# A recommendation tower on eight cores: one iteration of the step loop handles one step from its rows to its scaled z

**Profile.** How to read it: one execution, slowest core, us unless ns; L and a number is a source line. 1 busy time by engine, 2 the same in 40 slices (tenths; PEclk the granted TensorE clock), 3 DMA queues, 4 the chain that set the end, 5 groups by cost and what they waited for, 6 DMA issues and landing times.

```text
span 142.4 us, 3017 instructions; the slowest of 8 cores (139.3 to 142.4 us)
## 1 busy us (share of the span) xinstructions
PE 94.8 (67%) x1218; PEld 77.4 (54%) x1218; DVE 69.3 (49%) x143; ACT 53.6 (38%) x133; POOL 94.7 (67%) x90
## 2 busy tenths in 40 slices
PE   0052382595755998399940000599999998999994
PEld 0042171583622993496740000348669887999992
DVE  1689806705879339524510000669889076061250
ACT  3014545133264168150862000047677174312222
POOL 0688777878888888888797879985786908200200
PEclk9999999999985579758996555559999999999999
DMA  4899229310501010111010101000000000000000
GB/s 108 187 306 297 47 33 313 95 28 19 165 14 30 14 28 9 28 23 26 11 32 16 21 18 18 0 0 5 0 5 0 5 5 0 7 7 0 0 0 0
DMA packets 4420, 6.83 MB, mean 48 GB/s; under 512 B 1267, under 2 KB 2294, under 8 KB 4406
## 3 DMA queue, kind: packets, MB, share of 16 engines
q1 hardware_dynamic: 2054, 4.50, 10.7%
q0 software_dynamic: 1664, 1.71, 6.2%
q10 hardware_dynamic: 688, 0.44, 1.0%
HBM read 6.64 MB, written 0.00 MB: 47 GB/s over the span
## 4 chain that ended last, share of the span: by engine, by line
POOL 50%; PE 30%; issue 12%; DVE 3%; DMA 2%; ACT 1%; POOLq 0%
POOL emb L302 38%; POOL wl_c L294 9%; PE z_ps L367 5%; PE form_ps L399 4%; PE top_ps L399 4%; PE gram_ps L378 2%; PE top_ps L419 2%; PE moved_ps L389 2%; DMA ids_sb<-in_ids 2%; PE z_ps L419 2%; PE u_ps L354 2%; POOL items L264 2%; POOL z_n L258 2%; PE u_ps L399 1%; PE end_ps L399 1%
## 5 line engine op out<-in xcount | busy, mean ns | idle before, releaser
L302 POOL DMA_INDIRECT emb<-in_table,idx x52 | 54.4, 1046 | 18.2 <-issue 14.5
L367 PE MATMUL z_ps<-u_sb,ws_z 128*128 128x512 f32 x32 | 18.9, 719 | 2.4 <-ACT u_sb L565 2.4
L817 DVE TENSOR_TENSOR z_n<-z_ps,z_rs 128x512 f32<-128x512 f32 x16 | 11.1, 691 | 19.1 <-POOL items L264 18.6
L378 PE MATMUL gram_ps<-items 128*32 128x32 f32 x512 | 7.1, 204 | 17.8 <-POOL items L264 17.5
L258 POOL TENSOR_TENSOR z_n<-z_n,late_sb 128x512 f32<-128x512 f32 x11 | 12.5, 1136 | 8.3 <-DVE z_n L817 8.3
L378 PEld LDWEIGHTS gram_ps<-items 128*32 128x32 f32 x512 | 6.1, 115 | 18.7 <-POOL items L264 17.9
L334 PE MATMUL form_ps<-front_sb,emb 128*128 128x128 f32 x26 | 6.4, 378 | 13.1 <-DMA emb<-in_table,idx 13.1
L334 PEld LDWEIGHTS form_ps<-front_sb,emb 128*128 128x128 f32 x26 | 4.2, 191 | 19.5 <-DMA emb<-in_table,idx 13.8
L354 PE MATMUL u_ps<-wsi_w,emb_s 128*128 128x192 f32 (+4 forms) x64 | 13.8, 374 | 0.4 <-DVE emb_s L800 0.4
L807 DVE TENSOR_REDUCE z_sum<-z_sq 128x16 f32<-128x512 f32 x16 | 10.5, 678 | 6.6 <-ACT z_sq L572 6.5
L264 POOL TENSOR_TENSOR items<-z_n,late_sb 128x512 f32<-128x512 f32 x11 | 13.0, 1179 | 0.9
(11 more groups left out here) (113 smaller groups left out, 165.0 us busy)
## 6 DMA issues: line engine op xcount, KB each, us to landing
wl<-in_wl_pairs SPq DMA_DIRECT2D x4, 512.0 KB, 11.6
w<-in_w_top SPq DMA_DIRECT2D x1, 1280.0 KB
emb<-in_table,idx POOLq DMA_INDIRECT x52, 2.5
w<-in_w_top SPq DMA_DIRECT2D x1, 512.0 KB
front_sb<-in_front SPq DMA_DIRECT2D x1, 503.0 KB, 6.4
dense<-in_dense_t ACTq DMA_DIRECT2D x1, 256.0 KB
wd<-in_wd_t ACTq DMA_DIRECT2D x1, 128.0 KB
ids_sb<-in_ids SPq DMA_DIRECT2D x1, 52.0 KB, 2.9
```

The source lines that it names most:

```text
L302: pool.indirect_dma_start(emb[:, t, j, h, :], None, table, bass.IndirectOffsetOnAxis(ap=idx[:, k:k + 1], axis=0)).then_inc(gathered[s], 16)
L367: pe.matmul(z, ws_z[:, h, :], u_sb[s % 2][h][:, :, :].rearrange("p b q -> p (b q)"), start=True, stop=True).then_inc(z_done, 1)
L378: last = pe.matmul(gram_ps[PR * q:PR * (q + 1), s % 2, g, :], items[:, c, 1:PR + 1], items[:, c, 0:PR], start=True, stop=True)
L817: dve.tensor_tensor(z_n[h][:, :, :], z_ps[h][:, :, :], z_rs[h][:, :].unsqueeze(2).to_broadcast([P, QB, PR]), ALU.mult).then_inc(z_read, 1)
```

**Starting point.**

- time, median of 3 runs: 144.68 us (144.47 to 149.9)
- time of the profiled execution: 144.23 us
- its span, slowest core (all cores): 142.4 us (139.3 to 142.4)
- busy: TensorE, VectorE, ScalarE, GpSimd: 94.8, 69.3, 53.6, 94.7 us
- last gather issued until: 86.5 us
- gathers: 52 of 1,046 ns mean, pauses: 8 of 1,645 ns mean: 54.4 and 13.2 us
- chain that ended last, by engine: GpSimd 50%, TensorE 30%, issue 12%, VectorE 3%
- ScalarE: copy of `emb_t`, of one stream of `u_sb`, square of one `z_ps`: 0.47, 0.59, 0.59 us
- VectorE: sum of one `z_sq`, scale of one `z_ps` to `z_n`: 0.68, 0.69 us
- GpSimd: one `weigh`, one `shift`: 1.14, 1.18 us

**Task.**

```python
e = stack([tbl_n[ids[:, n]] for n in range(26)], axis=1)        # 2048 x 26 x 64
x = layer_norm(dense_t @ Wd.T, gd, bd)                           # 2048 x 128
y = layer_norm(einsum('bnd,ed->bne', e, Ws), gs, bs)             # 26 -> 128 wide items
y = layer_norm(einsum('bne,pn->bep', y, Wsi), gsi, bsi)          # compressed to 32 items
T = concat([x[:, None, :], swapaxes(y, 1, 2)], axis=1)           # 33 items of 128
Z = einsum('bnd,bmd->bnm', T, T)                                 # pairs of items
out = layer_norm(Z[:, TRIL_I, TRIL_J] @ Wl.T, gl, bl)[:, :384]   # 528 -> 512, 384 kept
h = concat([out, dense_t], axis=1)
h = relu(h @ W_top1 + b_top1)
h = relu(h @ W_top2 + b_top2)
y = h @ W_top3                                                   # 2048 x 1
```

**Modification.** The step loop of every engine is put in another order: iteration s takes step s from the transposition of its rows to its scaled z, and pairs step s-1 behind its projection; nothing of a later step is begun in it. VectorE weighs and shifts the items of steps 0 to 5 and one stream of steps 6 and 7 (in iteration s+1, between `scale_emb` and `sum_z`); GpSimd keeps the other stream of steps 6 and 7. The pauses for `centre_wl` on GpSimd begin at gather 16. `over_pairs` of the first unit goes behind the pairs of iterations 5 and 6, its `hidden_1` before the compression of step 7. The products of the dense features and the constants go behind the pairs of iterations 2 to 4. The bank of `gram_ps` is guarded one step earlier.

Runs of removed lines are cut with "...".

```diff
--- before.py
+++ after.py
@@ -32,7 +32,7 @@
 SPAN = (P - 1 + N - 1) // N + 1
 STEP_B = STREAMS * QB
 UNITS = TILES
-BY_POOL = {2: (0, 1), 3: (0, 1), 4: (0, 1), 5: (0, 1), 6: (0, 1), 7: (1,)}
+BY_POOL = {6: (1,), 7: (1,)}
 UB = B // UNITS
 
 
@@ -71,9 +71,8 @@
     COLS = TILES * PAIRS * STREAMS
     WL_PARTS = 4
 
-    CONST_BEFORE_U = {0: (0, 1), 1: (2, 3)}
-    BEFORE_U = {STEPS - 2: (0,)}
-    AFTER_M = {STEPS - 2: (1, 2, 3), STEPS - 1: (4, 5, 6, 7)}
+    SUM_BEHIND = {STEPS - 3: (0, 1, 2, 3), STEPS - 2: (4, 5, 6, 7)}
+    CENTRE_FROM = 16
     MOST = max(len(new_pairs(i)) for i in range(QUARTERS))
 
     with ExitStack() as ctx:
@@ -287,7 +286,7 @@
         def _(pool):
             def centre_wl(n):
 
-                late = n - (COLS - 4 * JJ)
+                late = n - CENTRE_FROM
                 if late >= 0 and late % 4 == 0 and late // 4 < JJ:
                     jj = late // 4
                     pool.wait_ge(wl_step, 2 * jj + 2)
@@ -315,12 +314,12 @@
                                        pair_sq[:, c, :], ALU.add).then_inc(sq_added, 1)
 
 
-            for s in BY_POOL:
-                for h in BY_POOL[s]:
-                    weigh(pool, s, h)
-                    shift(pool, s, h)
-            for v in range(UNITS):
-                add_squares(v)
+            weigh(pool, STEPS - 2, 1)
+            shift(pool, STEPS - 2, 1)
+            add_squares(0)
+            weigh(pool, STEPS - 1, 1)
+            shift(pool, STEPS - 1, 1)
+            add_squares(1)
 
         @block.tensor
         def _(pe):
@@ -370,8 +369,8 @@
             def pair(s, h):
 
                 pe.wait_ge(items_ready[h], s + 1)
-                if h == 0 and s >= 2:
-                    pe.wait_ge(gram_read, s - 1)
+                if h == 0 and s >= 1:
+                    pe.wait_ge(gram_read, s)
                 for bl in range(QB):
                     c = columns(s, h).start + bl
                     g, q = h * (QB // Q) + bl // Q, bl % Q
@@ -474,57 +473,51 @@
                 last = pe.matmul(x_ps, wd[:, f, :], dense[:, f, :], start=f == 0, stop=f == FC - 1)
             last.then_inc(x_done, 1)
             pe.wait_ge(form_ready, 2)
-            transpose(0)
-            pe.wait_ge(x_copied, 1)
-            pe.matmul(z_ps[1][:, :, :].rearrange("p b q -> p (b q)")[:, 0:B], ones[:, :], x_sq[:, :], start=True,
...
-            pe.wait_ge(sums_ready, 1)
-            pe.wait_ge(x_std, 1)
+
             for s in range(STEPS):
+                transpose(s)
+                if s == 0:
+                    pe.wait_ge(x_copied, 1)
+                    pe.matmul(z_ps[1][:, :, :].rearrange("p b q -> p (b q)")[:, 0:B], ones[:, :], x_sq[:, :], start=True,
+                              stop=True).then_inc(x_summed, 1)
+                if s >= 2:
+                    move(s - 2)
+                apply_form(s)
+                if s == 0:
+                    pe.wait_ge(wsi_ready, 2)
+                if s == STEPS - 1:
+                    pe.wait_ge(w1_ready, ZC)
+                    hidden_1(0, range(H1C))
+                compress(s)
+                if s == 0:
+                    pe.wait_ge(ws_g_ready, 1)
+                    pe.wait_ge(bias_row_in, 16 * STREAMS)
+                    pe.wait_ge(sums_ready, 1)
+                    pe.wait_ge(x_std, 1)
                 project(s, 0)
                 project(s, 1)
-                if s + 2 < STEPS:
-                    transpose(s + 2)
-                if s == STEPS - 2:
+                if s == STEPS - 1:
+                    sum_squares(0)
+                if s >= 1:
+                    if s == 1:
+                        pe.wait_ge(x_ready, 3)
+                    pair(s - 1, 0)
+                    pair(s - 1, 1)
+                if s == 2:
+                    pe.wait_ge(late_in, 16)
+                    pe.wait_ge(w1_in, 16)
+                    dense_hidden_const(range(H1C))
+                if s in (3, 4):
+                    dense_hidden(s - 3)
+                if s == STEPS - 3:
                     pairs_ready(0)
                     pe.wait_ge(wl_ready, JJ)
                     pe.wait_ge(dense_ready, 2)
-                if s == 0:
-                    pe.wait_ge(late_in, 16)
-                    pe.wait_ge(w1_in, 16)
...
-                    pair(s - 1, 1)
-            pe.wait_ge(w1_ready, ZC)
+                over_pairs(0, SUM_BEHIND.get(s, ()))
             move(STEPS - 2)
             pair(STEPS - 1, 0)
             pair(STEPS - 1, 1)
-            hidden_1(0, range(2))
             move(STEPS - 1)
-            hidden_1(0, range(2, H1C))
-            sum_squares(0)
             pairs_ready(1)
             over_pairs(1, range(2 * OC))
             hidden_1(1, range(1))
@@ -655,47 +648,39 @@
             act.activation(x_raw[:, :], x_ps, ACT.Copy)
             act.activation(x_sq[:, :], x_ps, ACT.Square).then_inc(x_copied, 1)
 
-            copy_emb_t(0)
-            act.wait_ge(x_summed, 1)
-            act.activation(x_sd[:, :], z_ps[1][:, :, :].rearrange("p b q -> p (b q)")[:, 0:B], ACT.Sqrt, bias=eps[:, :],
...
-            copy_emb_t(1)
-            copy_u(0)
             for s in range(STEPS):
-                square_z(s, 0)
+                copy_emb_t(s)
                 if s == 0:
-                    std_emb(1)
-                square_z(s, 1)
-                std_z(s, 0)
...
-                if s == 1:
-                    add_const()
+                    act.wait_ge(x_summed, 1)
+                    act.activation(x_sd[:, :], z_ps[1][:, :, :].rearrange("p b q -> p (b q)")[:, 0:B], ACT.Sqrt,
+                                   bias=eps[:, :], scale=1.0 / E).then_inc(x_std, 1)
                 if s >= 2:
                     regroup(s - 2)
                 if s == 0:
-                    centre_wl(JJ - 1)
+                    centre_wl(JJ // 2)
+                std_emb(s)
+                copy_u(s)
+                square_z(s, 0)
+                square_z(s, 1)
+                std_z(s, 0)
+                std_z(s, 1)
+                if s >= 1:
+                    copy_gram(s - 1)
+                if s == 0:
+                    centre_wl(JJ // 2 + 1)
+                    centre_wl(JJ // 2 + 2)
                 if s == 1:
+                    centre_wl(JJ // 2 + 3)
+                if s == 2:
+                    add_const()
                     scale_w1(0)
                     scale_w1(1)
                     scale_w1(2)
-                if s in (2, 3):
-                    read_dense(s - 2)
-                if s + 2 < STEPS:
-                    std_emb(s + 2)
-            copy_gram(STEPS - 2)
-            read_pairs(0, 1)
+                if s in (3, 4):
+                    read_dense(s - 3)
+                if s == STEPS - 2:
+                    read_pairs(0, 0)
+                    read_pairs(0, 1)
             regroup(STEPS - 2)
             copy_gram(STEPS - 1)
             regroup(STEPS - 1)
@@ -839,53 +824,35 @@
                     dve.wait_ge(hid1_added, 2 * v + half + 1)
                     dve.tensor_scalar(hidden1[v][:, cs, :], hid_b[:, cs, :], 0.0, None, ALU.max).then_inc(hidden1_ready, 1)
 
-            times_emb(0)
-            sum_emb(0)
-            variance_emb(0)
...
-            sum_emb(1)
-            variance_emb(1)
             for s in range(STEPS):
-                ahead = s + 2 < STEPS
-                own = [h for h in range(STREAMS) if h not in BY_POOL.get(s, ())]
+                times_emb(s)
+                sum_emb(s)
+                variance_emb(s)
+                rstd_emb(s)
+                scale_emb(s)
+                if s == 0:
+                    dve.wait_ge(x_std, 1)
+                    dve.wait_ge(late_in, 16)
+                    dve.reciprocal(x_rs[:, :], x_sd[:, :]).then_inc(x_ready, 1)
+                    dve.wait_ge(x_ready, 1)
+                    dve.tensor_tensor(x_n[:, :], x_raw[:, :], x_rs[:, :], ALU.mult).then_inc(x_ready, 1)
+                    dve.wait_ge(x_ready, 2)
+                    dve.tensor_scalar(items[:, :, 0], x_n[:, :], part("gd"), part("bd"), ALU.mult,
+                                      ALU.add).then_inc(x_ready, 1)
+                if s >= 1:
+                    own = [h for h in range(STREAMS) if h not in BY_POOL.get(s - 1, ())]
+                    for h in own:
+                        weigh(dve, s - 1, h)
+                    for h in own:
+                        shift(dve, s - 1, h)
                 sum_z(s, 0)
-                if s == 0:
-                    rstd_emb(1)
-                    scale_emb(1)
                 sum_z(s, 1)
                 rstd_z(s, 0)
                 scale_z(s, 0)
                 rstd_z(s, 1)
                 scale_z(s, 1)
-                if ahead:
-                    times_emb(s + 2)
-                if 0 in own:
...
-                if 1 in own and ahead:
-                    shift(dve, s, 1)
+            weigh(dve, STEPS - 1, 0)
+            shift(dve, STEPS - 1, 0)
             for v in range(UNITS):
                 rstd_top(v)
```

(34 more changed lines are left out.)

**Outcome.** New time over old: 1.273, so slower.

The changed kernel takes 183.55 us (median of 4 runs, 182.37 to 197.37) against 144.57 us for the kernel before in the same job: 1.273 times as long, with a 95% interval of 1.264 to 1.281. The direction was forecast, the size was not: 153 us and a range of 142 to 164 us. Runs in which one die ends late at a lower clock count as slow and are left out of the ratio, but in the fast runs of the changed kernel too cores 0 to 3 end later than cores 4 to 7, cores 1 and 3 by most, where the cores of the kernel before lay within some 3 us of one another.

A forecast was written before the change was run, and what follows sets the result against it. A serial chain of about 11 us a step sets the pace: start near 34 us, six chains 66, other products 12, step 7 projected near 120; tail 27, time 149, lower clock some 4 more: 153 us, range 142 to 164.

The forecast's parts named there:

- That the chain would set the pace, not the gathers: Step loop: each step becomes one serial chain of about 11 us, against some 10.3 us of gathers a step.
- A chain of 11 us for one step at full clock: Step loop: copy, form, product to compression, u copy, projection, deviations and gram copy, with hand-overs about 11 us.
- The clock at 4 us in all: TensorE often at its lower clock: projection 3.78 instead of 1.9 us over half the steps, other products; some 4 us more.
- Twelve microseconds for the products between the chains: Between two chains: constants, dense products, w1 scalings and sums over pairs add about 12 us before step 7's projection.
- A tail of 27 us from the last projection: End of the kernel: from step 7's projection, near 120 us, a tail of 27 us to a span of 147.
- the saving from the sums and the hidden layer: Tail: the first unit's sums and hidden layer move out of it, saving about 2.7 us.
- 120 us forecast for the last projection: End of the step loop: step 7 is projected near 120 us, where it was 112.82 us before.
- the forecast's terms of 34, 66 and 12 us: Up to step 7's projection: step 1 starts near 34 us, six chains take 66, products between chains about 12.

**Why the prediction was right in its direction and wrong in its size.**

**The main cause is the new order of the step loop.** It makes each step one serial chain, which runs for a great part at TensorE's lower clock. The four combinations of the two parts of the change show it: neither part 144.0 us, items on VectorE alone 143.4 us, new order alone 184.7 us, both 183.6 us. The order costs 40 us with the items on either engine. On cores 4 to 7 alone, in the same four combinations, the times are 141.1, 129.7, 177.2 and 168.1 us: the order costs 36 to 38 us there, and the items on VectorE give 9 to 11 back. Of the loss of 39 us some 27 are thus seen on cores 4 to 7, and 12 are late hand-overs of TensorE, results that the engines behind it see late, on the slowest cores (24 to 26 and 15 to 17 in other runs of the changed kernel).

**That the chain would set the pace, not the gathers: right.** The changed kernel projects a step every 15.6 us on core 6, against about 10.2 us of gathers. When the next step's transposition, copy and form were put ahead of the current step's deviations, cores 4 to 7 ended 15 to 18 us earlier (150.2 us).

**A chain of 11 us for one step at full clock, from the copy of its rows to the deviations of its z: about right.** With spare products filling TensorE's wait for VectorE, the step from the second to the third projection took 11.2 us, 1.0 of it a centring on ScalarE that the 11 us did not hold. It is one step; the steps behind it had more products in their chains and took 13 to 16 us.

**The clock at 4 us in all: this term was mis-sized, and most of the miss on cores 4 to 7 is here.** In the chain TensorE stands still in each step for 2.6 us or more (VectorE's variances and scaling) and again for the copy of u, and the projection then takes 3.78 us instead of 1.91 to 2.00, the compression 2.46 to 2.52 instead of 1.37, the form up to 1.65 instead of 0.95: 3.6 us a step at most, and seven of the eight projections took 3.4 us or more. Between the starts of the projections of step 1 (43.27 us) and of step 7 on core 6, the chain holds six projections, six compressions and six forms; they took 42.9 us, where the lengths at full clock make 26.1: about 17 us for the clock instead of 4. The forecast's own figures gave more than 4: 1.9 us more for each of half of the eight projections are 7.6. TensorE's mean granted clock on core 6 was 0.78 from 24 to 86 us and 0.77 from 86 to 137 us, between its levels of 1.2 and 2.4 GHz. In the kernel before it was no higher while gathers went on (0.77 from 24 to 87 us), but there the chain that ended last runs through the gathers; in the new order the slow products themselves are the chain. The spare products alone brought 10 to 13 us back (155.1 us). The Trainium skill, "TensorE: Matmul & The Clock Gate", section "HAM oscillation — how this bites in real kernels", describes bursts of products that each start at the lower clock because TensorE waited for a DMA before them; these durations agree with that, with waits for VectorE and ScalarE in place of the DMA.

**Twelve microseconds for the products between the chains (constants, dense features, w1 scalings, sums over pairs): a little low.** From the end of a projection to the next form the chain needs about 2.5 us with nothing between (an estimate from the step of 11.2 us: 3.5 less the centring). In the five steps that hold such products core 6 took 6.8, 4.9, 3.9, 6.4 and 5.4 us, about 15 us more in all.

**A tail of 27 us from the last projection: too short.** It takes 30.5 us on core 6 (137.48 to 168.0 us). Most of the saving from the sums and the hidden layer that left it is lost again: the first 48 products over the second unit's pairs take 7.84 us, and 5.36 us before, again at the lower clock. The rows of the chain, after and before:

```profile
148.66 7.84 PE form_ps L398 x48
...
125.57 5.36 PE form_ps L399 x48
```

**What stood nowhere in the sum: the late hand-overs, 12 us.** Core 1 projects step 1 with core 6 (43.3 us on both), step 3 14.8 us after it and step 7 12.2 us after it: all is lost while gathers go on, and nothing later. TensorE's results are seen late there (2.6 and 3.1 us between the end of a form and VectorE's start, with ScalarE released within 0.1 us of VectorE both times), and its small products of step 0 start in groups of at most four. The kernel before had such waits too: on its core 5 VectorE waited 21.1 us in two waits whose releaser the trace doesn't show, and that core ended at 139.3 us like the others. There the items that GpSimd prepares behind the gathers were ready at 87.6 us, and the pairs that use them, at 89.10 us, did not wait for them: the lateness lay almost whole under the wait for the items. This also explains the missing gain of the items alone: 129.7 us on cores 4 to 7, but 137.1 to 144.9 us on cores 1 and 3. What makes TensorE's hand-overs late is not settled; with three quarters of the small products of the pairs of steps 0 to 2 gone, on another chip, five cores were still 6 to 10 us behind the rest.

In sum, for the slowest core: 120 us forecast for the last projection, 17.5 more on core 6, 12.2 more on core 1, and a tail of 30.5 us make 180.2 us, the span measured. The 120 us follow from the forecast's terms of 34, 66 and 12 us only with some 8 us more from the start of step 1 to its projection; on core 6 that projection came at 43.27 us.

**What to carry to other kernels.**

Before a software pipeline is taken apart, add up one step's chain at TensorE's lower clock as well, since the serial order puts waits of TensorE into the chain; here the lower clock added some 3 us a step to a chain of 11. A long wait in a tuned kernel can hide other delays: when it is removed, look at all cores, not at the mean, for what it had covered. And test the parts of a combined change one at a time: here one of them was worth 9 to 11 us on half of the cores, and the other cost 36 to 40.

**What was not expected of the hardware.**

On some cores the engines that wait for TensorE start long after the end that the trace gives for its products, while gathers go on: with the items alone, on core 3, ScalarE started 11.5 us after the compression that it waited for (28.8 to 40.35 us) and VectorE 15.1 us after the form (29.7 to 44.77 us). From the timeline of that core (start us, us, engine line op [idle before <-releaser]):

```profile
26.49 2.34 PE L354 MATMUL u_ps<-wsi_w,emb_s 128*128 128x160 f32 x8
...
28.63 1.08 PE L341 MATMUL form_ps<-form,emb_t 128*128 128x128 f32 x6
...
40.35 1.21 ACT L565 ACTIVATE u_sb<-u_ps 64x512 f32<-64x512 f32 x2 [13.12 <-remote]
...
44.77 0.56 DVE L774 TENSOR_TENSOR prod<-form_ps,emb 128x384 f32<-128x384 f32 x1 [17.66 <-remote]
```

The ends of products are modelled in the trace, so these rows do not tell a late signal from products that ended late. In the changed kernel, on core 1, the small products of step 0 go on after 46 of 64 in groups of at most four about 0.76 us apart. On one chip cores 1 and 3 were hit most, with cores 4 to 7 nearly undisturbed; on another it was cores 4 to 7 and core 3.

The rows name nothing that ends these waits, and the cause is left open. One thing lies beside them: on core 1 of the changed kernel the small products of steps 0 and 1 are interrupted at 48.3 and 70.0 us, just as a block of 0.02 MB moves on an instruction queue (from 48.0 and 70.0 us). On core 6 such blocks move at 48.3 and 62.8 us with no interruption, so a late supply of instructions to TensorE is a rival that no run here has tested.
